# First values group loaded and projected ahead of the queries in a gated cross-attention block

### What is the reference?

```python
def attention(hidden_states, key_value_states, ...):
    x = _rmsnorm(hidden_states, ln_weight)
    h_q = (x @ w_q.T).reshape(b, lq, H, DH)          # H = 32, DH = 128, D = 512
    h_k = (key_value_states @ w_k.T).reshape(b, lk, H, DH)
    h_v = (key_value_states @ w_v.T).reshape(b, lk, H, DH)
    score = jnp.einsum('bqhd,bkhd->bhqk', h_q, h_k) + position_bias[None]
    score = softmax(where(mask, score, -inf)), 0 where masked
    attn = jnp.einsum('bhqk,bkhd->bqhd', score, h_v).reshape(b, lq, H * DH)
    return hidden_states + attn @ w_out.T

x = x + tanh(g_xattn[0]) * attention(_layernorm(x), ctx_4096, mask, ...)
x = x + tanh(g_ffn[0]) * ffn_with_lora(_layernorm(x), ...)
```

### What was edited?

The block of values 0 is loaded third instead of fifth. TensorE projects it as soon as the normalized x is ready, then takes queries 0, the first of four chunks of queries 1, scores 0, the other three chunks of queries 1, scores 1, the turned probabilities 0, keys 2, attention 0 and queries 2. ScalarE and VectorE split values 0 ahead of the queries, and several splits and copies of groups 0 to 3 change places; on ScalarE the exponentials of group 0 now stand ahead of the copy of queries 1. The mask is loaded behind the values 0, bias 0 behind queries 1 and bias 1 behind keys 2. `USED` names what `PLACE[...] + 1` was. No work is added or taken away.

```diff
--- before.py
+++ after.py
@@ -33,13 +33,15 @@
 
 
 
-STREAM = [("k", 0), ("k", 1), ("q", 0), ("q", 1), ("v", 0)]
+STREAM = [("k", 0), ("k", 1), ("v", 0), ("q", 0), ("q", 1)]
 for _it in range(NATIVE, G):
     STREAM += [("k", _it), ("q", _it), ("v", _it - 1), ("o", _it - 2)]
 STREAM += [("v", G - 1), ("o", G - 2), ("o", G - 1)]
 
 BLOCKS = STREAM + [("f", 0)]
 PLACE = {block: n for n, block in enumerate(BLOCKS)}
+
+USED = {block: n + 1 for n, block in enumerate(BLOCKS)}
 
 
 def is_split(block):
@@ -192,15 +194,15 @@
                     if is_split(before):
                         sp.wait_ge(part_split, parts_through(NTH[before]))
                     else:
-                        sp.wait_ge(block_used, n - STAGES + 1)
+                        sp.wait_ge(block_used, USED[before])
                 sp.dma_start(stage[:, n % STAGES, :, :], source).then_inc(stage_in[n % STAGES], 16)
                 if n == 0:
                     sp.dma_start(x_tok[:, :], x).then_inc(x_in, 16)
-                if block == ("q", 0):
+                if block == ("v", 0):
                     sp.dma_start(mask_u8[:, :], mask).then_inc(mask_in, 16)
-                if block in (("q", 1), ("v", 0)):
-                    load_bias(1 - g)
-                if kind == "k" and g > 2:
+                if block == ("q", 1):
+                    load_bias(0)
+                if kind == "k" and g >= NATIVE:
                     load_bias(g - 1)
                 if block == ("v", G - 1):
                     load_bias(G - 1)
@@ -297,8 +299,8 @@
             def keys_turned(g):
                 turned("k", g, ps_kt[g], cx_t, range(NC))
 
-            def queries_turned(g):
-                turned("q", g, ps_qt[g], xn_t, range(NC))
+            def queries_turned(g, chunks):
+                turned("q", g, ps_qt[g], xn_t, chunks)
 
             def project(kind, g, bank, l_hi, l_lo):
 
@@ -422,15 +424,16 @@
             turn(xs_tok, ps_x, x_turned)
             turned("k", 1, ps_kt[1], cx_t, range(NC - 1, NC))
             pe.wait_ge(xn_ready, 1)
-            queries_turned(0)
-            queries_turned(1)
+            values(0)
+            queries_turned(0, range(NC))
+            queries_turned(1, range(1))
             score(0)
-            values(0)
+            queries_turned(1, range(1, NC))
             score(1)
+            turn_probs(0)
             keys(2)
-            turn_probs(0)
+            attend(0)
             queries(2)
-            attend(0)
             turn_keys(2)
             values(1)
             out_project(0, range(HG)).then_inc(block_used, 1)
@@ -524,28 +527,28 @@
                 m, n = NTH[kind, g], PLACE[kind, g]
                 parts = range(PARTS[m]) if part is None else (part,)
                 if m >= RING and parts[0] == 0:
-                    act.wait_ge(block_used, PLACE[SPLIT[m - RING]] + 1)
+                    act.wait_ge(block_used, USED[SPLIT[m - RING]])
                 for h in parts:
                     own = slice(h * NC // PARTS[m], (h + 1) * NC // PARTS[m])
                     wait_block(act, n)
                     a.copy(w_hi[:, m % RING, own, :], stage[:, n % STAGES, own, :]).then_inc(part_hi, 1)
 
             def turned_kt(g):
-                act.wait_ge(block_used, PLACE["k", g] + 1)
+                act.wait_ge(block_used, USED["k", g])
                 a.copy(k_t[:, g % 2, :], ps_kt[g][:, :]).then_inc(kt_ready, 1)
 
             def turned_qt(g):
-                act.wait_ge(block_used, PLACE["q", g] + 1)
+                act.wait_ge(block_used, USED["q", g])
                 a.copy(q_t[:, g % 2, :], ps_qt[g][:, :]).then_inc(qt_ready, 1)
 
             def copy_k(g):
-                act.wait_ge(block_used, PLACE["k", g] + 1)
+                act.wait_ge(block_used, USED["k", g])
                 if g > NATIVE:
                     act.wait_ge(k_turned, g - NATIVE)
                 a.copy(k_tok[:, :], ps_k[:, :]).then_inc(k_copied, 1)
 
             def copy_q(g):
-                act.wait_ge(block_used, PLACE["q", g] + 1)
+                act.wait_ge(block_used, USED["q", g])
                 if g > NATIVE:
                     act.wait_ge(q_turned, g - NATIVE)
                 a.copy(q_tok[:, :], ps_q[:, :]).then_inc(q_copied, 1)
@@ -561,7 +564,7 @@
                 a.copy(q_t[:, g % 2, :], ps_turn[:, :]).then_inc(qt_ready, 1)
 
             def copy_v(g):
-                act.wait_ge(block_used, PLACE["v", g] + 1)
+                act.wait_ge(block_used, USED["v", g])
                 if g >= 1:
                     act.wait_ge(pv_done, g)
                 a.copy(v_tok[:, :], ps_v[:, :]).then_inc(v_copied, 1)
@@ -584,7 +587,7 @@
             def attended_hi(g):
                 act.wait_ge(pv_done, g + 1)
                 if g >= 2:
-                    act.wait_ge(block_used, PLACE["o", g - 2] + 1)
+                    act.wait_ge(block_used, USED["o", g - 2])
                 a.copy(at_hi[:, g % 2, :], ps_pv[:, :]).then_inc(at_hi_done, 1)
 
             act.dma_start(rows[0:NC, :], ln_w.rearrange("(c p) -> c p", c=NC)).then_inc(rows_in, 16)
@@ -594,22 +597,22 @@
             act.wait_ge(cx_in, 16)
             a.copy(cx_hi[:, :, :], cx_t[:, :, :]).then_inc(cx_hi_done, 1)
             turned_kt(0)
+            act.wait_ge(rows_spread, 1)
+            a.activation(gate[:, :], ps_gate, ACT.Tanh).then_inc(gate_ready, 1)
+            hi("v", 0)
             turned_kt(1)
             act.wait_ge(xn_ready, 1)
             a.copy(xn_hi[:, :, :], xn_t[:, :, :]).then_inc(xn_hi_done, 1)
+            copy_v(0)
             turned_qt(0)
-            hi("v", 0, 0)
-            act.wait_ge(rows_spread, 1)
-            a.activation(gate[:, :], ps_gate, ACT.Tanh).then_inc(gate_ready, 1)
+            hi("k", 2, 0)
+            exps(0)
             turned_qt(1)
-            hi("v", 0, 1)
-            hi("k", 2)
-            exps(0)
-            copy_v(0)
+            hi("k", 2, 1)
             hi("q", 2)
-            copy_k(2)
             copy_pt(0)
             hi("v", 1)
+            copy_k(2)
             attended_hi(0)
             hi("o", 0)
             exps(1)
@@ -617,8 +620,8 @@
             copy_q(2)
             hi("k", 3)
             copy_v(1)
+            hi("q", 3)
             copy_pt(1)
-            hi("q", 3)
 
             for it in range(NATIVE + 1, G):
                 if it > NATIVE + 1:
@@ -628,10 +631,10 @@
                     attended_hi(it - 2)
                     copy_k(it)
                 else:
+                    hi("v", it - 1)
                     copy_k(it)
                     attended_hi(it - 2)
                     copy_qt(it - 1)
-                    hi("v", it - 1)
                     hi("o", it - 2)
                 if it + 1 < G:
                     hi("k", it + 1)
@@ -724,23 +727,27 @@
             dve.wait_ge(norm_out_ready, 1)
             link(v.tensor_scalar(y_tok[:, :], x_tok[:, :], mean_var[:, 0:1], rstd, ALU.subtract, ALU.mult))
             v.tensor_scalar(xs_tok[:, :], y_tok[:, :], rms, None, ALU.mult).then_inc(xs_done, 1)
-            dve.wait_ge(rows_spread, 1)
+
+            dve.wait_ge(gate_ready, 1)
             v.tensor_copy(cols[:, :], ps_cols).then_inc(cols_ready, 1)
+            lo("v", 0, 0)
             dve.wait_ge(cols_ready, 1)
             dve.wait_ge(x_turned, 1)
             v.tensor_tensor(xn_t[:, :, :], chunked(ps_x[:, :]), ln_w_cols.unsqueeze(2).to_broadcast([P, NC, S]),
                             ALU.mult).then_inc(xn_ready, 1)
+            lo("v", 0, 1)
             dve.wait_ge(xn_hi_done, 1)
             v.tensor_tensor(xn_lo[:, :, :], xn_t[:, :, :], as_f32(xn_hi[:, :, :]), ALU.subtract).then_inc(xn_split, 1)
             dve.wait_ge(mask_ready, 1)
             link(v.tensor_reduce(row_best[:, :], mask_add[:, :], AX.X, ALU.max))
             link(v.tensor_scalar(row_used[:, :], row_best[:, :], -0.5 * MASKED, None, ALU.is_ge))
-            lo("v", 0)
             softmax_in(0)
-            lo("k", 2)
+            lo("k", 2, 0)
             softmax_out(0)
-            lo("q", 2)
+            lo("k", 2, 1)
+            lo("q", 2, 0)
             softmax_in(1)
+            lo("q", 2, 1)
             lo("v", 1)
             attended_lo(0)
             lo("o", 0)
@@ -750,8 +757,8 @@
                                    op0=ALU.mult, op1=ALU.add).then_inc(base_ready, 1)
             lo("k", 3)
             lo("q", 3)
+            lo("v", NATIVE)
             attended_lo(NATIVE - 1)
-            lo("v", NATIVE)
             softmax_in(NATIVE)
             lo("o", NATIVE - 1)
             softmax_out(NATIVE)
@@ -777,7 +784,7 @@
             lo("f", 0, 0)
             attended_lo(G - 1)
 
-            dve.wait_ge(block_used, PLACE["o", G - 2] + 1)
+            dve.wait_ge(block_used, USED["o", G - 2])
             dve.wait_ge(base_ready, 1)
             link(v.scalar_tensor_tensor(out=x_base[:, :], in0=ps_out[:, :], scalar=gate[:, 0:1], in1=x_base[:, :],
                                         op0=ALU.mult, op1=ALU.add))
```

### What did one profiled run look like?

One profiled execution on the slowest core, in us unless ns is written; L12 is line 12 of the kernel. 1 busy time (PEld: TensorE's weight loads), 2 busy tenths in 40 slices (PEclk: granted clock), 3 DMA queues, 4 the chain that ended last, 5 costly groups with the idle time before them and its releaser, 6 DMA issues.

```text
span 141.0 us, 2068 instructions; the slowest of 8 cores (139.2 to 141.0 us)
## 1 busy us (share of the span) xinstructions
PE 130.3 (92%) x760; PEld 113.1 (80%) x760; DVE 102.4 (73%) x106; ACT 96.7 (69%) x157; POOL 21.9 (16%) x25
## 2 busy tenths in 40 slices
PE   5349999999998999989999999999999999999992
PEld 5249999977785688868888888888888888889891
DVE  0124012369999985999999779967996798999562
ACT  3200112489969969999978988899789699992300
POOL 2002011012003000300030003000730078100320
PEclk9965899999999999999999999999999999999999
DMA  5999999999999999999999999999999991000002
GB/s 121 222 308 328 330 309 348 370 328 323 334 347 360 328 332 377 346 332 340 336 345 301 289 331 328 351 360 365 307 329 354 335 335 69 0 0 5 0 0 74
DMA packets 7079, 38.42 MB, mean 272 GB/s; under 512 B 921, under 2 KB 1182, under 8 KB 2846
## 3 DMA queue, kind: packets, MB, share of 16 engines
q1 hardware_dynamic: 7056, 38.29, 81.6%
q10 hardware_dynamic: 14, 0.00, 0.0%
HBM read 38.03 MB, written 0.26 MB: 272 GB/s over the span
## 4 chain that ended last, share of the span: by engine, by line
PE 72%; DVE 11%; DMA 6%; issue 5%; ACT 4%; SPq 0%; ACTq 0%
DVE w_lo L686 7%; DMA stage<-weights_dram 6%; PE ps_pv L403 5%; PE ps_k L287 5%; PE ps_out L364 4%; PE ps_k L314 3%; ACT w_hi L531 3%; PE ps_q L309 3%; PE ps_v L309 3%; PE ps_v L310 3%; PE ps_q L310 3%; PE ps_q L314 3%; PE ps_out L359 3%; PE ps_v L314 3%; PE ps_out L361 3%
## 5 line engine op out<-in xcount | busy, mean ns | idle before, releaser
L686 DVE TENSOR_TENSOR w_lo<-stage,w_hi 128x2048 fp32r<-128x2048 f32 (+1 forms) x33 | 68.8, 2109 | 11.8 <-ACT w_hi L531 11.6
L531 ACT CAST w_hi<-stage 128x2048 fp32r<-128x2048 f32 (+1 forms) x33 | 55.3, 1707 | 0.4 <-DMA stage<-weights_dram 0.4
L246 POOL TENSOR_TENSOR bias_mask<-bias_stage,mask_add 128x512 f32<-128x512 f32 x8 | 10.3, 1292 | 85.4 <-DVE scores L694 71.9
L580 ACT ACTIVATE prob<-scores,neg_max 128x128 f32<-128x128 f32 x32 | 12.5, 395 | 2.5 <-DVE neg_max L697 2.5
L309 PE MATMUL ps_v<-w_hi,cx_hi_t 128*128 128x512 f32 x32 | 13.3, 416 | 0.0
L310 PE MATMUL ps_v<-w_hi,cx_lo_t 128*128 128x512 f32 x32 | 12.6, 394 | 0.0
L359 PE MATMUL ps_out<-w_hi,at_hi_t 128*128 128x512 f32 x28 | 11.3, 403 | 0.0
L361 PE MATMUL ps_out<-w_hi,at_lo_t 128*128 128x512 f32 x28 | 10.9, 390 | 0.0
L287 PE MATMUL ps_k<-cx_t,stage 128*128 128x128 f32 x32 | 6.6, 399 | 4.5 <-DMA stage<-weights_dram 4.5
L287 PEld LDWEIGHTS ps_k<-cx_t,stage 128*128 128x128 f32 x32 | 6.4, 311 | 4.7 <-issue 4.7
L309 PE MATMUL ps_k<-w_hi,cx_hi_t 128*128 128x512 f32 x24 | 10.0, 415 | 0.0
(11 more groups left out here) (148 smaller groups left out, 238.0 us busy)
## 6 DMA issues: line engine op xcount, KB each, us to landing
stage<-weights_dram SPq DMA_DIRECT2D x32, 1024.0 KB, 20.3
bias_stage<-bias_dram SPq DMA_DIRECT2D x8, 256.0 KB, 19.6
stage<-w_t_dram SPq DMA_DIRECT2D x1, 1024.0 KB, 21.0
cx_t<-ctx_t_dram SPq DMA_DIRECT2D x1, 256.0 KB, 2.9
x_tok<-x_dram SPq DMA_DIRECT2D x1, 256.0 KB, 8.0
lora_b_sb<-lora_bt_dram SPq DMA_DIRECT2D x1, 256.0 KB, 14.5
lora_a_t<-lora_a_dram SPq DMA_DIRECT2D x1, 256.0 KB, 17.5
ffn_bias_b<-ffn_bias_dram SPq DMA_DIRECT2D x1, 256.0 KB, 21.3
```

The source lines that it names most:

```text
L531: a.copy(w_hi[:, m % RING, own, :], stage[:, n % STAGES, own, :]).then_inc(part_hi, 1)
L580: last = a.activation(prob[:, j, :], scores[:, j, :], ACT.Exp, bias=neg_max[:, j:j + 1], scale=1.0, accum_out=row_sum[:, j:j + 1])
L686: v.tensor_tensor(w_lo[:, m % RING, own, :], stage[:, n % STAGES, own, :], as_f32(w_hi[:, m % RING, own, :]), ALU.subtract).then_inc(part_ ...
```

### What were the times without the change?

| what | value |
|---|---|
| time, median of 3 runs | 142.36 us (142.25 to 142.57) |
| profiled execution | 142.79 us, span of its slowest core (5) 141.0 us |
| spans of the 8 cores | 139.2 to 141.0 us |
| PE, PEld, DVE, ACT, POOL busy | 92%, 80%, 73%, 69%, 16% of the span |
| DMA | 38.42 MB, mean 272 GB/s, done after about 117 us |
| chain that ended last | PE 72%, DVE 11%, DMA 6%, issue 5%, ACT 4% |

### What did the forecast say?

TensorE was taken to set the end from about 9 us, with gains only where it waits for splits. A 0.9 us cost less 2.2 won back gave -1.3, taken as -1.0: 141.4 us, range 140.7 to 142.4.

### Did it help?

Run time went down by 0.69%.

The changed kernel took 141.56 us (median of 20 runs, before 142.49 us beside it): ratio 0.9931, 95% interval 0.9911 to 0.9952, so about 1.0 us faster. The profiled execution took 141.51 us, the span of its slowest core (7) is 139.7 us, the cores lie between 137.9 and 139.7 us. Ratios, and averages over runs, leave out the slow runs (of the changed kernel's twenty those of 143.04 and 157.28 us).

The account below looks back on a forecast made before the run.

Parts of the forecast that it names:

- about 3.1 us in two stretches: TensorE waiting for splits: about 1.6 us lost from 32.25 to 47.09 us and 1.5 from 47.09 to 62.68.
- 1.5 us lost between keys 3 and keys 4: Stretch from 47.09 to 62.68 us takes 15.59 us, against 14.12 for a smooth loop iteration with the same work.
- The early split in idle time: Split of values 0, about 2.3 us on VectorE and 1.9 on ScalarE, moves into idle time between 20.40 and 32.25.
- The price, 0.9 us for the copy of queries 1: Ahead of scores 1, TensorE waits for a 0.59 us copy that stands behind four exponentials of 0.395 us: 0.9 us.
- each score pass at about 0.9 us: On TensorE, each score pass itself stays as it was, about 0.9 us.
- The sum: For this core, 0.9 - 2.2 = -1.3 us by the queues, taken as -1.0.
- 2.2 of the 3.1 us come back: Both engines reach keys 2 earlier, so most of TensorE's 3.1 us lost is won back, about 2.2.
- later stalls go only in part: Reason for taking -1.0 us instead of -1.3: the later stalls may go only in part.
- behind keys 4 TensorE is busy all the time and keeps the gain: Behind 62 us TensorE stays busy and keeps the gain; the DMA ends at 117 us, well ahead of the last use.

### Why was the prediction right, and which of its terms were not?

**The main cause of the gain** is that both splitting engines were late until keys 4, and that the change made them early: by splitting values 0 in time in which they were idle, and by moving four splits ahead of small copies that wait for TensorE. On the median core of one profiled execution each, the way from the end of keys 1 to the start of keys 4 was 41.94 us in the kernel before. With the early load and split alone it was 41.47 us (ratio of the times to the kernel before 0.9962). With all of the change but TensorE's old order it was 40.87 us (0.9933), and with all of the change 40.42 us (0.9931). With the four moves taken back from the changed kernel it was 41.44 us again, and the ratio 0.9989; with these moves alone, added to the kernel before, it was 41.41 us, while the time decided nothing (1.0004).

TensorE's new order has a part of its own in this. With values 0 loaded ahead of queries 0 and TensorE's old order, TensorE waited up to 1.42 us for the block of queries 0; the new order takes values 0 first and has no such wait. Two small parts of the change, the splits of keys 2 and queries 2 in halves on VectorE and the moved loads of mask and biases, were never run by themselves.

**What bounds the kernel.** The forecast put the loss into the time in which TensorE waits for splits, about 3.1 us in two stretches. That was right: in the changed kernel TensorE has no such wait left up to keys 5 on any core, and keys 3 to keys 4 takes 14.09 to 14.13 us, the loop's pace. One size was off: the forecast had 1.5 us lost between keys 3 and keys 4, since it took the start of keys 4 from a window cut at 62.68 us; TensorE's timeline has it at 62.44, so 15.35 - 14.12 = 1.2 us were lost, and about 2.8 us in both stretches instead of 3.1.

**The early split in idle time.** Right, and visible on VectorE of the changed kernel (core 7). The first half of values 0 is split at 17.77 us, the second at 20.62, at a length of 1.23 and 1.22 us, where the kernel before did them at 25.89 and 29.39:

```profile
17.77 1.23 DVE L689 TENSOR_TENSOR w_lo<-stage,w_hi 128x1024 fp32r<-128x1024 f32 x1 [0.77 <-ACT w_hi L534]
20.02 0.69 DVE L736 TENSOR_TENSOR xn_t<-ps_s,cols 128x512 f32<-128x512 f32 x1 [1.02 <-PE ps_s L296]
20.62 1.22 DVE L689 TENSOR_TENSOR w_lo<-stage,w_hi 128x1024 fp32r<-128x1024 f32 x1
```

**The price, 0.9 us for the copy of queries 1.** The mechanism was right (scores 1 wait for the copy, and the copy stands behind the four exponentials); the pause was 1.08 us on the slowest core and 1.07 to 1.08 on the others. The forecast also held each score pass at about 0.9 us. From the first matmul of a pass to the first one behind it the two passes took 0.82 and 0.88 us before and 0.97 and 0.96 us after, a small cost that the sum leaves out. The pause is a true cost: with the copy 0.95 us later the stretch up to keys 3 grew by 0.95 to 0.98 us on the two cores whose clock held. Yet it isn't a cost that going back would save: with TensorE's old order there was no such pause, and TensorE waited for splits, and on some cores for the block of queries 0, instead, ratio 0.9933.

**The sum.** The forecast said that 2.2 of the 3.1 us come back, less 0.9, so -1.3 by the queues, and took -1.0. The median core measured 41.94 - 40.42 = 1.5 us won up to keys 4; with the pause of 1.08 added that is 2.6 us of waits won back, 0.4 more than forecast. On the slowest core of the kernel before (42.06 us) against that of the changed one (40.42) it is 1.6 us. The time fell by 142.49 x (1 - 0.9931) = 1.0 us. So the figure of 1.0 was hit, but not for the reason given (that later stalls go only in part): they went wholly, and other things took a part back. That the forecast came out so close is in this part luck.

**The step that did not hold on every core: behind keys 4 TensorE is busy all the time and keeps the gain, since the DMA ends well ahead.** That the DMA ends at 117 us says nothing about whether each block lands in time. From keys 4 to the end the cores took 78.76 us in the median against 78.48 before. On core 6, which took longest for this part (79.34 us), ScalarE waited for weights just there:

```profile
89.61 1.91 ACT L534 CAST w_hi<-stage 128x2048 fp32r<-128x2048 f32 x1 [0.76 <-DMA stage<-weights_dram]
92.48 1.91 ACT L534 CAST w_hi<-stage 128x2048 fp32r<-128x2048 f32 x1 [0.97 <-DMA stage<-weights_dram]
```

and the chain of waits of that core goes through it, from the landing at 92.4 us over both parts of the split and the softmax to the turned probabilities:

```profile
67.78 24.63 DMA stage<-weights_dram
...
92.48 1.92 ACT w_hi L534
...
94.43 0.06 DVE w_lo L689
...
96.64 0.69 DVE scores L697
...
98.64 1.16 DVE w_lo L689
...
101.05 0.99 DVE prob_n L708
...
102.08 0.66 PE ps_pt L296 x4
```

The iteration that holds this took 14.83 us instead of 14.11. The kernel before is not free of it: its core 0 had an iteration of 14.84 us and took 79.17 us for this part. It had waits of ScalarE for weights on 6 of 8 cores, 20 us in sum and 7.1 on the longest, the changed kernel on 7 of 8, 39 us in sum and 9.1 on the longest. With 1.25 MB less to load, the changed kernel took 78.57 us for this part in the median. With TensorE's old order and all loads it took 78.53 us, though, so 0.28 us more in one execution is weak evidence that the change itself brings this loss.

Nor did late weights set the time of this execution. Its slowest core, 7, had no wait of ScalarE for weights and took 78.54 us behind keys 4, the slowest core of the kernel before 78.56 us. These two cores are the ones that came out of keys 1 last, at 20.76 and 20.38 us against 19.0 on the earliest, and their mean granted clock over the span, 0.976, is the lowest of their execution: they ran longest at the lower clock under keys 0. The slowest of 8 cores makes the time, and it gained less than the average core: over the runs the average core took 138.76 us in the changed kernel and 139.91 us in the kernel before (as it ran beside the experiments), 1.15 us less, while the slowest core of each run took 139.74 and 140.60 us, 0.86 us less. So of the 1.5 us won up to keys 4 a part is lost behind keys 4 on the average core, and a part because the cores of the changed kernel lie further apart. The size of the first part, and why the cores lie further apart, stay open.

### What carries over to other kernels?

When TensorE waits for an engine that prepares its operands, look for idle time of that engine earlier in the program and move the next block's preparation there, together with its load. Let TensorE take that block first, too: a block loaded earlier makes another one land later, and with the old order TensorE waited up to 1.42 us for it. Then put each preparation ahead of every small operation that itself waits for TensorE. Before counting such a gain as kept, look at every core for waits on the DMA behind the place: an end of the DMA long before the end of the kernel doesn't mean that each block comes in time. And price a new pause of TensorE by its length, but keep it short: one that doubled from 1.08 to 2.02 us cost 0.95 us on two cores and 2.5 us on six.

### What did the hardware show beside?

**A short pause took the clock.** With ScalarE's copy of queries 1 put behind one more split, TensorE paused for 2.02 us instead of 1.08. It went on for 0.4 to 1.3 us at the full clock, and then the granted clock fell to the lower level on 6 of 8 cores: on core 1 the mean was 0.56 over 3.88 us. On cores 0 and 3, with the same pause, it stayed at 1.00. The six cores lost 1.6 us more than the two up to keys 3. After the pause of 1.08 us no core's stretch grew: it was 26.30 to 26.33 us on all eight. The Trainium skill, "TensorE: Matmul & The Clock Gate", Part 1, lists two states of the clock gate, 1.2 and 2.4 GHz. The traces of these runs agree: under keys 0 the granted clock was 0.50 on core 7 of the changed kernel (9.40 to 14.00 us) and 1.00 on core 5, and 0.65 on core 7 from 14 to 16 us, the stretch in which it changed.

**VectorE is slowed by GpSimd.** The split of half a block (128x1024) took 1.21 to 1.23 us wherever no GpSimd operation ran beside it, and 1.86 to 1.87 us on each of the eight cores where GpSimd's addition of bias and mask (1.27 us) did, before and after the change. Changed kernel, core 7, VectorE and then GpSimd:

```profile
30.67 1.86 DVE L689 TENSOR_TENSOR w_lo<-stage,w_hi 128x1024 fp32r<-128x1024 f32 x1
```

```profile
30.18 1.27 POOL L248 TENSOR_TENSOR bias_mask<-bias_stage,mask_add 128x512 f32<-128x512 f32 x1 [4.67 <-DVE scores L697]
```

The two overlap by 0.78 us and the split takes 0.64 us longer. The Trainium skill, "Advanced Engine Details and Errata", Miscellaneous Facts, GPSIMD Details, says that GpSimd shares a read and a write interface with VectorE and conflicts with VectorE operations that have two inputs from SBUF. The split has two such inputs, the staged block and its high part, and the measured lengths agree.
